# One block in place of three: attention over heads, six layers and the last norm on one ring of PSUM

### Which function is being tuned?

```python
x = x + layernorm(attn(layernorm(x)))          # first stage, x: 2 x 1024 x 128
x = x + layernorm(ffn_net(layernorm(x)))       # six layers, then the last norm

def attn(x):                                   # per token: 16 heads of 8 attend to each other
    q, k, v = split(x @ Wqkv.T, heads=16)      # (b, n, 16, 8) each
    scores = einsum('bnhd,bngd->bnhg', q, k) / 8.0
    return einsum('bnhg,bngd->bnhd', softmax(scores), v) @ Wproj.T + bproj

def ffn_net(x):
    for i in range(6):
        x = local_attention_layer(shift_tokens(x)) + x   # 16 heads of 64, windows of 32 tokens
        x = ffn_layer(shift_tokens(x)) + x               # norm, two 341-wide halves, gelu, W2
    return x
```

### Which lines change?

The three blocks become one function, `network`, with one block and one ring of four PSUM slots for everything. The layers begin at step 16 of the first stage, while the norms of its last two groups still run, and the last norm's groups run under later tiles of the last layer. Some operations move inside the step of the layers as well (`y` stands ahead of `kT` and `mean`, ScalarE's `rsqrt` ahead of `values`), and the holds that the choice of slots uses are others. The products of the first stage now live in buffers that the layers use later (a weight buffer, `xsF`, the hidden buffer), so the weights of layer 1, `Wo` and the FFN of layer 0 are loaded later. The tables for the rotation of layer 0 are made at step 1 of the first stage. The schedule:

```diff
-STEPS = NT + 7
-    parts = {-4: ("mean0", "var0"), -3: ("xn",), 6: ("oT", "proj"), 7: ("mean1", "var1"), 8: ("x1",), 9: ("mean2", "var2"), 10: ("xT2",)}
-LATE = {"q": 0, "k": 0, "v": 1, "qT": 1, "kT": 1, "S": 1, "PT": 3, "O": 3, "W": 7, "mean": 8, "var": 8, "h": 9, "y": 10}
-STEP = ("q", "PT", "k", "qT", "W", "O", "kT", "mean", "y", "v", "var", "S", "h")
-HOLD = {'q': 4, 'k': 3, 'S': 2, 'var': 2, 'kT': 1, 'mean': 1, 'h2': 2, 'qT': 1, 'h1': 2, 'PT': 1}
+START = 16
+FIRST = {"tq": -1, "ts": 0, "mean0": -4, "var0": -3, "ot": 7, "pr": 8, "mean1": 9, "var1": 10, "mean2": 12, "var2": 13}
+LAYER = {"q": 0, "k": 0, "v": 1, "qT": 1, "kT": 1, "S": 1, "PT": 3, "O": 3, "W": 7, "mean": 8, "var": 8, "h": 9, "y": 10}
+END = {"emean": 11, "evar": 11, "rows": 12}
+STEP = ("mean1", "pr", "ot", "tq", "mean0", "mean2", "var1", "ts", "var0", "var2", "q", "PT", "k", "qT", "W", "O", "y", "kT", "mean", "v", "emean", "var", "S", "h", "rows", "evar")
+HOLD = {"q": 4, "k": 3, "S": 3, "var": 3, "kT": 1, "mean": 1, "h2": 2, "qT": 1, "h1": 2, "PT": 2, "tq": 2, "ts": 1, "ot": 2, "v": 2, "var1": 2}
+UNTIL = {"tq": 0, "ts": 11}
+LATE = {**FIRST, **{k: START + v for k, v in LAYER.items()}, **{k: START + (DEPTH - 1) * LT + v for k, v in END.items()}}
+LAST = START + TILES + 10
...
     for k, (kind, n) in enumerate(ORDER):
-        s = min(range(RING), key=lambda r: (free[r], r))
+        if kind in FIRST and BEGIN[-1] <= k < BEGIN[START]:
+            s = {"ts": n % 2, "tq": 2}.get(kind, 3)
+        else:
+            s = min(range(RING), key=lambda r: (free[r], r))
         where[kind, n] = (s, used[s])
-        free[s], used[s] = k + 1 + HOLD.get(kind, 1), used[s] + 1
+        until = BEGIN[n + LATE[kind] + 1] + UNTIL[kind] if kind in UNTIL else k
+        free[s], used[s] = until + 1 + HOLD.get(kind, 1), used[s] + 1
```

The order of each engine in one step, here ScalarE's and VectorE's new one:

```diff
+            for s in range(-1, LAST):
+                each(token_exp, at(s - 1, "ts"))
+                each(lambda g: norm_square(1, g), at(s, "mean1"))
+                each(first_shift, at(s - 1, "var2"))
+                each(copy_qk, at(s, "tq"))
+                each(token_columns, at(s, "ot"))
+                each(add_bias, at(s, "pr"))
+                each(lambda g: norm_square(2, g), at(s, "mean2"))
+                each(copy_v, at(s, "ts"))
...
+                each(lambda n: square(0, n), at(s, "q"))
+                each(lambda g: norm_square(0, g), at(s, "mean0"))
+                each(prob_columns, at(s, "PT"))
+                each(lambda n: square(1, n), at(s, "k"))
+                each(q_columns, at(s, "qT"))
+                each(exponentials, at(s - 1, "S"))
+                each(out_columns, at(s, "O"))
+                each(k_columns, at(s, "kT"))
+                each(ffn_square, at(s, "mean"))
+                each(ffn_rstd, at(s, "var"))
+                each(rsqrt, at(s, "q"))
+                each(values, at(s, "v"))
...
+            for s in range(-1, LAST):
+                each(token_soft, at(s - 1, "ts"))
+                each(head_products, at(s, "ts"))
+                each(value_products, at(s - 1, "ts"))
+                each(lambda g: centre(2, g), at(s, "mean2"))
+                each(lambda g: centre(1, g), at(s, "mean1"))
+                each(token_outputs, at(s - 1, "ts"))
+                each(lambda n: rotate(0, n), at(s, "q"))
...
-                    if i % LT == 7 and i // LT + 1 < DEPTH:
-                        tables(i // LT + 1)
+                if 0 <= i < TILES and i % LT == 13 and i // LT + 1 < DEPTH:
+                    tables(i // LT + 1)
```

More of the change, by code:

```diff
@@ L51, in grp @@
     return lambda g: t[:, g * GT:(g + 1) * GT]
-HV = 7
-QKV = 3 * H1 * D1
-STEPS = NT + 7
[L57 to L72, removed]
-    parts = {-4: ("mean0", "var0"), -3: ("xn",), 6: ("oT", "proj"), 7: ("mean1", "var1"), 8: ("x1",), 9: ("mean2", "var2"), 10: ("xT2",)}
-    return [(kind, g) for late, kinds in parts.items() for g in range(NG) if TPG * g + late == s and (g or late > 0) for kind in kinds]
@@ L463, in shift_copy @@
-def shift_copy(nc, src, dst, g):
-    col = xcol(g * GT)
-    nc.vector.tensor_copy(dst[0:64, col:col + GT], src[0:64, g * GT:(g + 1) * GT])
-    return nc.vector.tensor_copy(dst[64:P, col + 1:col + 1 + GT], src[64:P, g * GT:(g + 1) * GT])
 class Weights:
@@ L476, in __init__ @@
         self.dram = (wqkv, qs, ks, wo, lg, lb, w1, b1, w2, b2)
-        self.qkv, self.wo = sb("w_qkv", [P, 2, 3 * INNER]), sb("w_o", [P, NC, D])
+        self.qkv, self.late = sb("w_qkv", [P, 2, 3 * INNER]), sb("w_late", [P, NC * D + 2 * F + len(FCH) * D])
         self.scales = sb("qk_scales", [P, 2, 2, DH])
         self.lg, self.lb, self.b2 = sb("ln_g", [P, 1]), sb("ln_b", [P, 1]), sb("b2", [P, 1])
-        self.w1, self.b1, self.w2 = sb("w1", [P, 2 * F]), sb("b1", [P, 2, len(FCH)]), sb("w2", [P, len(FCH), D])
+        self.wo = self.late[:, 0:NC * D].rearrange("p (c o) -> p c o", c=NC)
+        self.w1 = self.late[:, NC * D:NC * D + 2 * F]
+        self.w2 = self.late[:, NC * D + 2 * F:].rearrange("p (c o) -> p c o", c=len(FCH))
+        self.b1 = sb("b1", [P, 2, len(FCH)])
         self.scales_loaded, self.qk_loaded, self.v_loaded = (
@@ L504, in load_ffn @@
             eng.dma_start(dst[:], src[layer].rearrange("(p q) -> p q", q=1)).then_inc(loaded, 16)
-        eng.dma_start(self.w1[:], w1[layer]).then_inc(loaded, 16)
+        eng.dma_start(self.w1, w1[layer]).then_inc(loaded, 16)
         for part in range(2):
@@ L511, in load_ffn @@
             eng.dma_start(self.w2[0:sz, i, :], w2[layer, off:off + sz, :]).then_inc(loaded, 16)
+H1_POOL = 9
+HV = H1 - H1_POOL
+LN_EXP = "natural_log_exp_and_others"
 LT = NT
@@ L517 @@
 RING = 4
-LATE = {"q": 0, "k": 0, "v": 1, "qT": 1, "kT": 1, "S": 1, "PT": 3, "O": 3, "W": 7, "mean": 8, "var": 8, "h": 9, "y": 10}
-STEP = ("q", "PT", "k", "qT", "W", "O", "kT", "mean", "y", "v", "var", "S", "h")
-LAST = TILES + LATE["y"] + 1
 SS_SCALE = float(2 ** 20)
-def tile_at(i, kind):
-    n = i - LATE[kind]
-    return n if 0 <= n < TILES else None
-def group_at(i, kind):
-    g, r = divmod(i - LATE[kind], TPG)
-    return g if r == 0 and 0 <= g < GROUPS else None
+START = 16
+FIRST = {"tq": -1, "ts": 0, "mean0": -4, "var0": -3, "ot": 7, "pr": 8, "mean1": 9, "var1": 10, "mean2": 12, "var2": 13}
@@ new lines, with at @@
+LATE = {**FIRST, **{k: START + v for k, v in LAYER.items()}, **{k: START + (DEPTH - 1) * LT + v for k, v in END.items()}}
+LAST = START + TILES + 10
+GROUP_KINDS = ("mean0", "var0", "ot", "pr", "mean1", "var1", "mean2", "var2", "W", "mean", "var", "h", "y", "emean", "evar", "rows")
+def at(s, kind):
+    per = TPG if kind in GROUP_KINDS else 1
+    n, r = divmod(s - LATE[kind], per)
+    first = 1 if kind in ("mean0", "var0") else 0
+    count = (TILES if kind in LAYER else NT) if per == 1 else (GROUPS if kind in LAYER else NG)
+    return n if r == 0 and first <= n < count else None
@@ L534, in pe_order @@
 def pe_order():
-    order = []
-    for i in range(LAST):
+    order = [("xin", 0), ("win", 0), ("mean0", 0), ("var0", 0), ("xin", 1), ("xin", 2), ("xin", 3)]
+    begin = {}
+    for s in range(-1, LAST):
+        begin[s] = len(order)
         for kind in STEP:
-            n = group_at(i, kind) if kind in ("W", "mean", "var", "h", "y") else tile_at(i, kind)
+            n = at(s, kind)
             if n is not None:
                 order += [(f"h{ch}", n) for ch in range(len(FCH))] if kind == "h" else [(kind, n)]
-    return order
@@ L546 @@
-ORDER = pe_order()
-HOLD = {'q': 4, 'k': 3, 'S': 2, 'var': 2, 'kT': 1, 'mean': 1, 'h2': 2, 'qT': 1, 'h1': 2, 'PT': 1}
+    return order, begin
+ORDER, BEGIN = pe_order()
 def assign_slots():
@@ L1016, in finish @@
-def finish(nc, c, out):
-    with ExitStack() as ctx:
-        sb = lambda n, s, d=F32: ctx.enter_context(nc.sbuf_tensor(n, s, d))
-        sem = lambda n: ctx.enter_context(nc.semaphore(n))
-        ps = ctx.enter_context(nc.psum_tensor("fin_ps", [P, 8, GT], F32))
-        xc, sd, z, rows = (sb(n, [P, T]) for n in ("e_xc", "e_sd", "e_z", "e_rows"))
-        mean_filled, xc_ready, sq_ready, var_filled, log_ready, sd_ready = (sem(f"e_{n}") for n in (
-            "mean_filled", "xc", "sq", "var_filled", "log", "sd"))
-        y_ready, z_ready, zT_filled, rows_ready, stored = (sem(n) for n in ("y_ready", "z_ready", "zT_filled", "rows_ready", "out_stored"))
-        with nc.Block() as block:
-            @block.sync
-            def _(sp):
-                for g in range(NG):
-                    sp.wait_ge(rows_ready, g + 1)
-                    sp.dma_start(out[g // 2, (g % 2) * GT:(g % 2 + 1) * GT, :].rearrange("(t p) d -> p t d", p=P),
-                                 grp(rows)(g).rearrange("p (t d) -> p t d", t=TPG)).then_inc(stored, 16)
-                sp.wait_ge(stored, 16 * NG)
-            @block.tensor
-            def _(pe):
-                def variance(g):
-                    pe.wait_ge(sq_ready, g + 1)
```

(52 more changed lines are left out.)

1422 lines of the change are left out of this document (698 added, 724 removed).

### What does the profiler show before the change?

One profiled execution on the slowest core, in us unless ns is written; L12 is line 12 of the kernel. 1 busy time (PEld: TensorE's weight loads), 2 busy tenths in 40 slices (PEclk: granted clock), 3 DMA queues, 4 the chain that ended last, 5 costly groups with the idle time before them and its releaser, 6 DMA issues. The chain is left out here.

```text
span 1831.6 us, 67475 instructions
## 1 busy us (share of the span) xinstructions
PE 1689.8 (92%) x30124; PEld 1045.9 (57%) x30124; DVE 1377.3 (75%) x1486; ACT 1041.1 (57%) x1357; POOL 1134.5 (62%) x578
## 2 busy tenths in 40 slices
PE   6774899999999998999999999999999999999986
PEld 4551465656555665666656565565656665666552
DVE  2972897787777877778868778778787887887832
ACT  2223565567556556556657656566756765665643
POOL 4763987565656666567656667656675665665611
PEclk9996899999999999999999999999999999999988
DMA  5000122122222112221213222213221221221210
GB/s 149 1 1 0 38 71 54 37 54 85 66 54 54 48 44 89 65 52 50 55 49 88 65 56 54 54 37 90 66 65 37 55 54 48 65 70 40 54 37 23
DMA packets 75892, 99.55 MB, mean 54 GB/s; under 512 B 22486, under 2 KB 35540, under 8 KB 75476
## 3 DMA queue, kind: packets, MB, share of 16 engines
q1 hardware_dynamic: 74916, 94.91, 19.0%
q10 hardware_dynamic: 688, 0.33, 0.1%
HBM read 18.64 MB, written 1.05 MB: 11 GB/s over the span
## 5 line engine op out<-in xcount | busy, mean ns | idle before, releaser
L674 POOL TENSOR_TENSOR rot<-rot 128x1024 f32<-128x1024 f32 x192 | 453.1, 2371 | 279.9 <-DVE rot L829 279.8
L680 POOL TENSOR_TENSOR rot<-rot,rsqrt 128x1024 f32<-128x1024 f32 x192 | 363.8, 1916 | 262.1 <-ACT rsqrt L725 262.1
L941 PE MATMUL ring<-w_qkv,xsA 128*128 128x512 f32 x768 | 373.2, 610 | 4.5 <-PEq L154 4.5
L716 ACT ACTIVATE squares<-ring 128x1024 f32<-128x1024 f32 x192 | 197.1, 1027 | 195.9 <-PE ring L941 195.5
L826 DVE TENSOR_TENSOR rot<-ring,rope_layer 128x1024 f32<-128x1024 f32 x192 | 234.7, 1222 | 90.2 <-ACT squares L716 77.6
L829 DVE TENSOR_TENSOR rot<-ring,rope_layer 128x1024 f32<-128x1024 f32 x192 | 233.0, 1214 | 0.0
L844 DVE TENSOR_REDUCE nmax_l<-ring 128x16 f32<-128x1024 f32 x96 | 117.2, 1220 | 154.0 <-PE ring L970 154.0
L837 DVE TENSOR_REDUCE ss<-squares 128x16 f32<-128x1024 f32 x192 | 220.4, 1189 | 0.2 <-issue 0.2
L955 PE MATMUL ring<-ident,rot 128*128 128x128 f32 x1536 | 208.6, 280 | 12.7 <-POOL rot L680 7.2
L988 PEld LDWEIGHTS ring<-pT,v_win 64*64 64x64 f32 x9216 | 194.2, 138 | 45.1 <-issue 45.1
L988 PE MATMUL ring<-pT,v_win 64*64 64x32 f32 x9216 | 206.2, 223 | 13.2 <-issue 13.2
(11 more groups left out here) (122 smaller groups left out, 2429.5 us busy)
## 6 DMA issues: line engine op xcount, KB each, us to landing
v_win<-v_tok SPq DMA_DIRECT2D x384, 128.0 KB, 2.4
v_win<-v_tok SPq DMA_DIRECT2D x384, 64.0 KB, 2.1
w_qkv<-in_L_ffn_Wqkv SPq DMA_DIRECT2D x18, 512.0 KB, 6.5
w_o<-in_L_ffn_Wo SPq DMA_DIRECT2D x24, 128.0 KB, 3.4
w<-in_L_ffn_W SPq DMA_DIRECT2D x6, 341.0 KB
xin<-in_L_attn_x SPq DMA_DIRECT2D x4, 256.0 KB, 4.6
rope<-in_rope SPq DMA_DIRECT2D x1, 1024.0 KB, 7.1
out<-e_rows SPq DMA_DIRECT2D x4, 256.0 KB, 2.3
```

Source lines behind the costliest of these rows:

```text
L674: nc.gpsimd.tensor_tensor(rot[:, x, n % 2, :], rot[:, x, n % 2, :], rot2[:, x, :], ALU.add).then_inc(rot_ready[x], 1)
L680: nc.gpsimd.tensor_tensor(hv, hv, yv[:, x * HEADS:(x + 1) * HEADS, None].broadcast_to([P, HEADS, DH]), ALU.mult).then_inc(unit_ready[x], 1)
L716: nc.scalar.activation(sqr[:, x, :], unit("qk"[x], n), ACT.Square).then_inc(sq_ready[x], 1)
L941: m = nc.tensor.matmul(ps[:, h * GT:(h + 1) * GT], c.xsA[:, tile_col(n):tile_col(n) + P], wt.qkv[:, layer % 2, f:f + GT], start=True, stop ...
```

### How fast was the old version?

| | us |
|---|---|
| median of 3 runs | 1823.33 (1821.54 to 1832.94) |
| the profiled execution's own time | 1833.4 |
| span of its profile | 1831.6 |
| TensorE (PE) busy | 1689.8 (92% of the span) |
| VectorE (DVE) busy | 1377.3 (75%) |
| GpSimd (POOL) busy | 1134.5 (62%) |
| ScalarE (ACT) busy | 1041.1 (57%) |

### What did the forecast say?

Where the change acts, chains of short operations were taken to bound the kernel, not one engine. 41 + 7 - 9 - 8 = 31 us, plus some 10 us estimated, gave 1782 us, range 1757 to 1806.

### Faster or slower?

The kernel now needs 1.4% more time.

The changed kernel takes 1855.99 us (median of 4 runs, 1850.53 to 1861.03), the kernel before 1827.28 beside it. The ratio is 1.0145, with a 95% interval of 1.0109 to 1.0182: about 1.5% slower. The profiled executions stand 17.1 us apart (spans of 1848.7 and 1831.6), less than the medians; single executions of one kernel lie some 16 us apart (1824.23 to 1840.31 in 19 runs of the kernel before).

The account below looks back on a forecast made before the run.

Parts of the forecast that it names:

- The new order of y, mean and the slots in all 96 tiles I count as nothing: In every layer tile: the new order of y, mean and the slots was taken to cost nothing.
- The strongest way to the other side: In all 96 tiles: new order and longer holds in the four-slot ring cost 0.6 us each, 58 us, giving about 1841.
- 41 us at the front by beginning the layers at step 16: At the front: tile 0 begins at step 16, about where 141.74 us stands, so some 41 us leave the path.
- 9 us of TensorE for the work moved under the first tiles: Under the first layer tiles: eight pairs of norm matmuls and four transposes cost about 9 us of TensorE.
- Some 10 us more from calmer queues, a warmer start and idle time in the ramp: First stage, ramp and drain: less queue hold-up, higher starting clock and idle time filled, an estimated gain of some 10 us.
- 7 us saved at the end and 8 us paid under tiles: At the last norm: one group's chain remains, saving 7 us; three groups' matmuls, about 8 us, move under tiles.

### Why was the prediction wrong?

The prediction was 1782 us, 41 less than before; the kernel became 1.45% slower (1855.99 us beside 1827.28). The main cause of the slowdown is a part of the change that was counted as nothing: ScalarE now computes `rsqrt`, the factor that GpSimd's scaling of q and k waits for, ahead of its copy of v. With it GpSimd's scaling starts just as VectorE makes its copies into `xsA`, the layers' input, and the affine step of the FFN norm, and VectorE's operations last until GpSimd's are over. The softmax step behind them then empties its PSUM slot late, and TensorE's next transposes wait for it: 24.6 us in the layers of the kernel before with just these two operations exchanged, for 5.1 without. With only these two ScalarE operations put back, the changed kernel took 1830.39 us beside 1831.13 (ratio 0.9987, 0.9966 to 1.0007); with only these two exchanged in the kernel before, that one took 1851.96 us (ratio 1.0108); with their new order kept and GpSimd made to wait for VectorE, the changed kernel took 1833.29 us (ratio 1.0011).

This is 25.6 of the 70 us between the forecast change (41 faster) and the measured one (28.7 slower). Without it the kernel ties with the one before and the forecast still fails. The second step that failed is the price of the norms laid under the first tiles, 9 us for a measured 31.5, with the 10 us of extra gain that was added without a row behind it.

- **"The new order of y, mean and the slots in all 96 tiles I count as nothing"**: the step behind the slowdown. Tiles 12 to 92 took 29.6 us more. In one execution each, 28.8 us of this were gone with the two ScalarE operations put back, and 18.2 with GpSimd made to wait. Two copies and an affine step of each group took about 1.4 and 2.0 us on average in place of 0.4 and 0.85. An operation was priced by its work, as if that were the same wherever it is placed. The prediction named the order of `y`, `mean` and the slots; ScalarE's order, which stood in the diff, was not priced at all.
- **The strongest way to the other side**, 0.6 us for each tile by the TensorE order and the longer holds, 1841 us: the right place, but the wrong agent, and by 0.37 us for each tile between 12 and 92. That 1841 lies nearer to the measured time than the forecast is luck. With the old order and holds alone put back the kernel still took 1849.53 us.
- **41 us at the front by beginning the layers at step 16**: right. The first layer matmul moved from 182.49 to 141.34 us.
- **9 us of TensorE for the work moved under the first tiles**: mis-sized. Tiles 0 to 12 lost 31.5 us, 16.4 of it TensorE's busy time and 15.1 its idle time. The price was the matmuls at full clock; over the first 16 us of the overlap the granted clock was 0.64 on average, between its two levels of 1.2 and 2.4 GHz, and two of the norm matmuls, which stand in TensorE's fixed order ahead of tile 1's product, held it up for 3.3 us each until VectorE and ScalarE had caught up with the chain. With the layers begun at step 26 these tiles took 169.4 us, so the loss comes with the overlap. With the two ScalarE operations put back they took 197.2, and with the norms of two groups left out as well 183.6, so 13.6 us are those norms; the cause of the rest stays open.
- **Some 10 us more from calmer queues, a warmer start and idle time in the ramp**: no run shows this gain. The start was warmer for tile 0 alone: its product ran at a granted clock of 1.00, for 0.50 in the kernel before, but over the 16.4 us from the start of ScalarE's square of its q the clock was 0.64, for 0.75. TensorE's idle time in tiles 0 to 12 grew from 12.0 to 27.1 us.
- **7 us saved at the end and 8 us paid under tiles**: right in the sum, and the sum by luck. Behind the last `W` product (attention output times `Wo`) 4.3 us were saved (36.6 for 40.9), and from tile 92 up to there 3.0 were paid (111.5 for 108.5). From tile 92 to the end 148.1 us passed for 149.4.

What is left without the main cause is a tie, where the spans of one execution each would give 10.4 us (1821.2 for 1831.6). The ratio allows a gain of 6 us at most. That a profile of each stands on the far side of its own median is part of it (the profiled execution with the two operations put back is the fastest of its ten); whether the new order and holds take another part is open.

### What carries over to other kernels?

When a change reorders one engine, ask which other engine starts earlier by it, and what runs on the third engine at that moment. An operation freed about 1 us too early on a side engine cost 1.1% in the kernel before and 1.4% in the changed one, and a wait that delayed it (1833.29 us for 1855.99) was about as good as the old order. Work that goes under the ramp of a pipeline costs more than its busy time on one engine: 31.5 us here for a forecast 9, about half of it idle time of TensorE behind chains in in-order queues.

### What did the runs show of the hardware?

A VectorE copy or `tensor_scalar` that begins within a GpSimd operation is stretched: its own duration grows, by about what is left of GpSimd's operation. A copy of 64x512 took 0.42 us, or 2.09 when it began near the start of a GpSimd operation of 1.9 us; an affine step of 128x512 took 0.55 or 2.01. Each of these that was stretched ended 0.28 to 0.29 us after GpSimd's operation; with the old TensorE order and holds put back, one copy that began later in such an operation took 1.26 us and ended 0.28 us after it as well. The `tensor_scalar` of 128x32 took 0.18 us with GpSimd idle; in 57 of 76 tiles of the changed kernel it began with 0.70 to 0.81 us of a GpSimd operation left and took 0.74 to 0.85. That was 48.6 us in all, and 51.5 us in the kernel before as well, so this stretch is no part of the difference.

TensorE's granted clock fell now and then also in the middle of the layers, in the profiled execution of every kernel here but one. Fours of tiles with a reading of 0.93 to 0.98 took 68 to 74 us in place of some 66. Of the 19 executions of the kernel before that stand beside the first four runs, the fastest (1824.23 us) had a mean granted clock of 0.975 and the slowest (1840.31) 0.965. What TensorE did before each of these falls is open.
